# Self-attention projections as three float32r products, and an earlier split of the cross attention's value weights

## The chip, the cores and the metric

The kernel runs as one program on one core of a Trainium2 chip. The metric is the device time of one execution in microseconds. Before the change it is 1516.21 us, the median of three runs (1515.05 to 1517.49).

## The reference

The input x has 8 batches of 64 tokens of width 512, the context 8 batches of 1601 tokens. Three layers follow one another, each added to x: a transformer decoder block, a gated delta rule, and a mixture of experts. The change is in the first one. What it computes there:

```python
x0 = layernorm(x)                              # 512 tokens (8 x 64) of 512
q = einsum('bsd,hde->bhse', x0, Wq1)           # 16 heads of 32
k = einsum('btd,hde->bhte', x0, Wk1)
v = einsum('btd,hde->bhte', x0, Wv1) + bv1
p = softmax(where(tril, q @ k.T / sqrt(32), -inf))
x1 = layernorm(concat_heads(p @ v) + x0, g1, be1)
# then: cross attention of x1 over the context (Wq2, Wk2, Wv2), layernorm,
# FFN 512 -> 2048 -> 512, layernorm; then the delta rule; then the experts
```

## The kernel before

All tokens of the self-attention are held as four tiles of 128 tokens (`NT` = 4), and a width of 512 as four chunks of 128 (`NC` = 4). The eight banks of PSUM are `bank[0]` to `bank[7]`; the profile names the first four `sc`, then `ring` (two banks), `turnbank` and `pv`. Each engine has its own program, written out by hand in one function per stage (`sp_self`, `pool_self`, `dve_self`, `act_self`, `pe_self`), and the engines meet by semaphores alone.

SP's queue issues the loads in the order x, Wq1, Wk1, Wv1 (`w_in[0..2]`), four rows of biases and gains, Wk2, Wv2, two context groups, Wq2. The third context group waits until the second normalisation has written its last tile.

DVE and POOL normalise x into `xa`; meanwhile PE runs small products on an identity to be busy (L343). PE turns `xa` by 16 transposes into banks 0 to 3. DVE copies banks 0 and 1, ACT banks 2 and 3, into `nT`, the turned tokens. After all four copies PE makes the Q projection as 16 float32 products into banks 0 to 3 (a block of 128x128 of the weights is stationary, 512 columns of `nT` move), then the K projection into banks 4 to 7 (L358). The trace has two records for one float32 product. Q and K leave PSUM by DVE (chunks 0 and 1) and ACT (chunks 2 and 3).

Then come per tile t of two batches: `scores(t)` (64 small products, L368), `values(t)` (four float32 products, L374), on DVE `shifted(t)` (mask, maximum, subtraction: L258, L261, L262), on ACT the exponential (L312), on both the copies of the values into `v1` and `v1s` (L225), on PE `turn_probs(t)` (eight transposes, L384) and `outputs(t)` (L399), and on DVE and POOL the second normalisation, `normalised(t)`. All copies of the values must be done before `turn_probs(0)`.

The cross attention already works with split operands. A float32 matrix is written once rounded to float32r (the high part, by ACT) and once as the rest (the low part, a subtraction on DVE or POOL). A product is then three products of float32r: high by high, high by low, low by high (L598 for keys, L608 for values). The weights Wk2 and Wv2 are split during the self-attention: on ACT at L303 and L315, on DVE at L245 and L267, the values' ones behind the first `shifted`. The first two context groups are split there too: ACT's high parts (`act_split`, L555), the second of them behind the last value copies, and POOL's low parts (`pool_split`, L562).

Behind `outputs(3)` PE starts two early projections of the context, turns the normalised tokens (L423), a third early projection, and projects the cross attention's queries in float32 (L431). These parts are not touched.

Of the kernel before, what the change touches and what calls it, by code (L numbers as in the profile page):

```python
# [42 lines left out]
def build(nc, a, out):  # L43
# [11 lines left out]
    def at(name, offset, shape, dt=F32):  # L55
        return nc.alloc_sbuf_tensor_at(name, shape, dt, offset=base + offset)
# [53 lines left out]
    w_in = [at(f"w_in{i}", R + 90112 + 8192 * i, [P, NC, D]) for i in range(3)]  # L110
    nT = at("nT", R + 115744, [P, NC, TOK])
    sa = at("sa", R + 123936, [P, NT, D])
    p1 = at("p1", R + 132128, [P, 2, 1024])
# [114 lines left out]
    def dve_self(dve, link):  # L228
# [17 lines left out]
        for c in (0, 1):  # L246
            dve.wait_ge(sem("self_proj_done"), NC + c + 1)
            dve.tensor_copy(kT1[:, c, :], bank[4 + c]).then_inc(sem("self_qk_copied"), 1)

        nmax16 = nmax[:, :, :].rearrange("p a b -> p (a b)")  # L250

        def shifted(t):
            dve.wait_ge(sem("scores_done"), t + 1)
            if t > 0:
# [12 lines left out]
        dve.tensor_tensor(wv_l[:, :, :], wv2[:, :, :], wv_h[:, :, :].bitcast(F32), ALU.subtract).then_inc(sem("split_low"), 1)  # L267
        values_copies(dve, dve.tensor_copy, 0)
# [26 lines left out]
    def act_self(act):  # L295
        for c in (2, 3):
            act.wait_ge(sem("turned"), 1)
            act.copy(nT[:, c, :], bank[c]).then_inc(sem("turned_copied"), 1)
        for c in (2, 3):
            act.wait_ge(sem("self_proj_done"), c + 1)  # L300
            act.mul(qT1[:, c, :], bank[c], SCALE).then_inc(sem("self_qk_copied"), 1)
        act.wait_ge(sem("kv2_loaded"), 32)
        act.copy(wk_h[:, :, :], wk2[:, :, :]).then_inc(sem("split_high"), 1)  # L303
        for c in (2, 3):
            act.wait_ge(sem("self_proj_done"), NC + c + 1)
            act.copy(kT1[:, c, :], bank[4 + c]).then_inc(sem("self_qk_copied"), 1)

# [5 lines left out]

        act.wait_ge(sem("kv2_loaded"), 32)
        act.copy(wv_h[:, :, :], wv2[:, :, :]).then_inc(sem("split_high"), 1)  # L315
        exponentials(0)
# [28 lines left out]
    def pe_self(pe):  # L345
# [59 lines left out]
        scores(0)  # L405
        pe.wait_ge(sem("matrix2_loaded"), 16)
        values(0)
# [141 lines left out]
    def act_split(act, x):  # L549

        w = GROUPS[LOADS[x][1]][1]
        act.wait_ge(sem(f"ctx_loaded{x % 3}"), 16 * (x // 3 + 1))
        if x >= 2:
            act.wait_ge(sem("job_done"), LAST_JOB[x - 2] + 1)
        act.copy(x_h[x % 2][:, :, 0:w], raw[x % 3][:, :, 0:w]).then_inc(sem("ctx_high"), 1)  # L555
# [684 lines left out]
    def pool_masks(pool, link):  # L1240
# [3 lines left out]
        pool.iota(zint[:, 1, :], pattern=[[1, P]], base=0, channel_multiplier=0).then_inc(sem("indices_ready"), 1)  # L1244
        pool.wait_ge(sem("xor_ready"), 1)
        link(pool.affine_select(out=Z[:, 0, :], in_=Z[:, 0, :], compare_op=ALU.is_gt, fill=0.0, base=0,
# [27 lines left out]
    def dve_xor(dve, link):  # L1274
        dve.wait_ge(sem("indices_ready"), 1)
        link(dve.tensor_tensor(zint[:, 0, :], zint[:, 0, :], zint[:, 1, :], ALU.bitwise_xor))
        link(dve.tensor_copy(Z[:, 0, :], zint[:, 0, :]))
        dve.tensor_copy(Z[:, 1, :], zint[:, 0, :]).then_inc(sem("xor_ready"), 1)

# [60 lines left out]
    def dve_delta(dve, link):  # L1340
# [18 lines left out]
        dve.wait_ge(sem("mix_tanh"), 1)  # L1359
        dve.scalar_tensor_tensor(mixr[:, :], trow[:, :], 1.0, mixr[:, :], ALU.add, ALU.mult).then_inc(sem("mix_silu"), 1)  # L1360
        dve.wait_ge(sem("mix_tanh"), 2)
# [123 lines left out]
    def act_delta(act):  # L1485
# [5 lines left out]
        act.activation(trow[:, :], mixr[:, :], ACT.Tanh, scale=0.5).then_inc(sem("mix_tanh"), 1)  # L1491
        act.wait_ge(sem("mix_silu"), 1)
        act.wait_ge(sem("hbias_ready"), 1)
# [336 lines left out]
    def dve_experts(dve, link):  # L1830
# [33 lines left out]
        dve.wait_ge(sem("margin_exp"), 1)  # L1864
        link(dve.tensor_scalar(rw[:, 0, :], rw[:, 1, :], 1.0, None, ALU.add))
# [222 lines left out]
    def act_experts(act):  # L2088
# [5 lines left out]
        act.wait_ge(sem("margin_ready"), 1)  # L2094
        act.activation(rw[:, 1, :], rw[:, 1, :], ACT.Exp).then_inc(sem("margin_exp"), 1)
        for h in (0, 1):
# [128 lines left out]
```

## Time and profile before

| | |
|---|---|
| median of three runs | 1516.21 us (1515.05 to 1517.49) |
| the profiled execution | 1516.03 us, of which the span of the core's records is 1514.8 us |
| PE matmul busy | 1455.1 us, 96% of the span |
| PE weight load busy | 1066.0 us, 70% |
| DVE / ACT / POOL busy | 746.1 us (49%) / 561.8 us (37%) / 253.1 us (17%) |
| PE's granted clock, mean | 0.984 of full |
| first 60 us | normalisation, projections, first scores and values |
| 60 to 94 us | probabilities, outputs and second normalisation of the four tiles |

The span is the time from the first to the last record of the profile. Busy time is an average over stages with different limits; which work sets the end in a stage is read from the chain of waits, the timeline and the waits themselves. Ends of matmuls are modelled, so the distance from start to start says more of the pace than a record's length.

### The profile page before, as it was taken

Reading aid. Unit: us, or ns where it says so; the run is one execution under the profiler, and the core shown is the slowest. Engines: PE = TensorE matmul, PEld = TensorE weight load, DVE = VectorE, ACT = ScalarE, POOL = GpSimd, SP = SyncE. Lnnn points to the kernel's source line nnn. Section 1 sums busy time; section 2 is a strip of 40 time slices with the busy share of each in tenths; the row PEclk is TensorE's granted clock in tenths of the full one; section 3 lists DMA queues with packets and bytes.
Section 4 is the critical chain, followed back from the end, with each engine's and each line's share of the span. In section 5 each row is a group of like instructions: output and inputs, shape, how many; then the busy total and the mean of one; then the engine's idle time right before and its main releaser. Section 6 shows DMA issues by size and latency. Waiting matters only on the chain.

```text
span 1514.8 us, 30228 instructions
## 1 busy us (share of the span) xinstructions
PE 1455.1 (96%) x12960; PEld 1066.0 (70%) x12960; DVE 746.1 (49%) x1288; ACT 561.8 (37%) x1179; POOL 253.1 (17%) x290
## 2 busy tenths in 40 slices
PE   9799899999999999999999998998989999999998
PEld 5469788888888888888878776786478744444444
DVE  3632232443544544535346466545976544444444
ACT  1323333344343443434444444451523133333332
POOL 1223222212121212121212230602061000000000
PEclk9889999999999999999999999999999999999999
DMA  7012211010101010101011035305100069999992
GB/s 263 2 35 89 67 46 43 22 46 22 47 22 43 26 43 22 47 22 46 22 43 47 24 129 200 105 0 211 39 3 30 32 219 347 347 347 347 348 346 83
DMA packets 85218, 159.97 MB, mean 106 GB/s; under 512 B 4576, under 2 KB 25056, under 8 KB 85088
## 3 DMA queue, kind: packets, MB, share of 16 engines
q1 hardware_dynamic: 85088, 158.06, 29.9%
q8 instruction: 104, 1.70, 0.5%
q14 instruction: 26, 0.21, 0.0%
HBM read 157.00 MB, written 1.05 MB: 104 GB/s over the span
## 4 chain that ended last, share of the span: by engine, by line
PE 88%; DVE 7%; ACT 2%; POOL 2%; issue 1%; DVEq 0%; ACTq 0%; POOLq 0%
PE ring L598 18%; PE ring L608 18%; PE ring L1972 7%; PE turnbank L644 6%; PE pv L2027 6%; PE pv L1972 4%; PE sc L625 4%; PE pv L663 3%; PE sc L1572 3%; PE sc L1140 3%; PE ring L1152 1%; POOL x_l L562 1%; PE sc L2043 1%; PE sc L358 1%; PE sc L431 1%
## 5 line engine op out<-in xcount | busy, mean ns | idle before, releaser
L562 POOL TENSOR_TENSOR x_l<-raw,x_h 128x384 fp32r<-128x384 f32 (+1 forms) x160 | 162.4, 1047 | 696.6 <-ACT x_h L555 696.4
L598 PE MATMUL ring<-x_h,wk_h 128*128 128x384 f32 (+1 forms) x512 | 186.9, 365 | 5.5 <-POOL x_l L562 5.5
L608 PE MATMUL ring<-wv_h,x_h 128*128 128x512 f32 (+2 forms) x520 | 191.4, 368 | 0.0
L752 ACT ACTIVATE prob<-sc,nm 128x384 f32<-128x384 f32 (+1 forms) x256 | 154.0, 612 | 98.7 <-DVE nm L846 56.5
L608 PE MATMUL ring<-wv_h,x_l 128*128 128x512 f32 (+2 forms) x520 | 181.6, 349 | 0.0
L608 PE MATMUL ring<-wv_l,x_h 128*128 128x512 f32 (+2 forms) x520 | 181.0, 348 | 0.0
L841 DVE TENSOR_REDUCE nm<-sc 128x2 f32<-128x898 f32 (+1 forms) x128 | 128.0, 1021 | 102.4 <-PE sc L625 102.4
L598 PE MATMUL ring<-x_h,wk_l 128*128 128x384 f32 (+1 forms) x512 | 177.2, 346 | 0.0
L598 PE MATMUL ring<-x_l,wk_h 128*128 128x384 f32 (+1 forms) x512 | 176.9, 346 | 0.0
L644 PE MATMUL turnbank<-ident,prob 128*128 128x128 f32 x880 | 137.0, 278 | 12.9 <-DVE pT L832 7.1
L832 DVE COPY pT<-turnbank 128x512 f32<-128x512 f32 x126 | 86.7, 688 | 101.6 <-PE turnbank L644 101.2
L644 PEld LDWEIGHTS turnbank<-ident,prob 128*128 128x128 f32 x880 | 103.1, 141 | 28.3 <-issue 9.2
L598 PEld LDWEIGHTS ring<-x_h,wk_h 128*128 128x128 f32 x512 | 97.6, 191 | 30.9 <-issue 29.2
L608 PEld LDWEIGHTS ring<-wv_h,x_h 128*128 128x128 f32 (+1 forms) x520 | 96.4, 185 | 27.6 <-issue 16.6
L1972 PE MATMUL ring<-w_raw,disp 128*64 128x512 f32 (+1 forms) x640 | 115.0, 596 | 0.0
L608 PEld LDWEIGHTS ring<-wv_h,x_l 128*128 128x128 f32 (+1 forms) x520 | 96.3, 185 | 14.7
L608 PEld LDWEIGHTS ring<-wv_l,x_h 128*128 128x128 f32 (+1 forms) x520 | 96.7, 186 | 11.4 <-issue 0.2
L598 PEld LDWEIGHTS ring<-x_l,wk_h 128*128 128x128 f32 x512 | 97.7, 191 | 1.6
L598 PEld LDWEIGHTS ring<-x_h,wk_l 128*128 128x128 f32 x512 | 97.3, 190 | 1.8
L742 ACT COPY pT<-turnbank 128x512 f32<-128x512 f32 x94 | 55.1, 586 | 96.7 <-PE turnbank L644 96.1
L825 DVE COPY v<-ring 128x512 f32<-128x512 f32 (+3 forms) x65 | 38.0, 584 | 106.1 <-PE ring L608 106.1
L825 DVE COPY kT<-ring 128x384 f32<-128x384 f32 (+1 forms) x64 | 36.7, 574 | 99.5 <-PE ring L598 99.3
(475 smaller groups left out, 2324.6 us busy)
## 6 DMA issues: line engine op xcount, KB each, us to landing
w_raw<-in_ew SPq DMA_DIRECT2D x96, 1024.0 KB, 11.1
raw<-in_ctxT SPq DMA_DIRECT2D x30, 768.0 KB, 4.3
raw<-in_ctxT SPq DMA_DIRECT2D x10, 900.0 KB, 4.7
wf1b<-in_wf SPq DMA_DIRECT2D x1, 2560.0 KB, 10.6
wf2b<-in_wf SPq DMA_DIRECT2D x1, 2560.0 KB, 16.8
wf1a<-in_wf SPq DMA_DIRECT2D x1, 1536.0 KB, 9.4
wf2a<-in_wf SPq DMA_DIRECT2D x1, 1536.0 KB, 12.8
xin<-in_x SPq DMA_DIRECT2D x1, 1024.0 KB, 5.7
```

Source lines behind the costliest of these rows:

```text
L562: pool.tensor_tensor(x_l[x % 3][:, c, 0:w], raw[x % 3][:, c, 0:w], x_h[x % 2][:, c, 0:w].bitcast(F32), ALU.subtract)\
L598: m = pe.matmul(ring[k % 2][:, 0:w], wt[:, c, e:e + P], xt[:, c, 0:w], start=c == 0 and n == 0, stop=c == NC - 1 and n == 2)
L608: m = pe.matmul(ring[k % 2][0:rows, 0:cols.stop - cols.start], xt[:, c, t1:t1 + rows], wt[:, c, cols], start=c == 0 and n == 0, stop=c == ...
L625: m = pe.matmul(sc[S * j:S * j + S, i, FIRST[r]:FIRST[r] + w], qT[rows, c, b * S:(b + 1) * S], kT[b % 2][rows, c, BASES[r][j]:BASES[r][j] ...
L644: m = pe.transpose(turned_bank(i)[0:w, s * P:(s + 1) * P], prob[:, head, t0:t0 + w], ident[:, :])
L742: act.copy(dst, src).then_inc(sem("turned_a"), 1)
L752: act.activation(prob[:, i, 0:WIDTHS[r]], sc[:, i, score_columns(r)], ACT.Exp, bias=nm[:, b % 2, r, h:h + 1], accum_out=psum[:, b % 2, r, ...
L825: dve.tensor_copy(dst, src).then_inc(sem("job_copied_v"), 1)
L832: dve.tensor_copy(dst, src).then_inc(sem("turned_v"), 1)
L841: ins = dve.tensor_reduce(new, sc[:, 2 * i:2 * i + 2, score_columns(r)], AX.X, ALU.max, negate=True)
L1972: k = pe.matmul(out, disp[:, c, columns], w_raw[n % NSLOT][:, c, :], start=c == 0, stop=c == NC - 1)
L2027: k = pe.matmul(down_bank[0:CAP, :], ht[:, 4 * q + f, :], wt[:, f, :], start=q == 0 and f == 0 and i == 0, stop=q == 3 and f == 3 and i == 2)
```

## The change

The self-attention's three projections are made of three float32r products each, where they were float32 products. For that, ACT writes high parts of Wq1 and Wk1 before it takes the turned tokens out of PSUM, then the high part of all four chunks of the tokens (`n1_h`, in the place of `nT`), then that of Wv1. DVE writes the low parts: of the tokens, straight from PSUM (`n1_l`), and of the three matrices, in place over the loaded weights. The order on PE for Q is: all high by high, chunk of the tokens by chunk; then high weights by low tokens; then low weights by high tokens, output by output. K and V are made output by output with the three kinds side by side. Q now goes to banks 4 to 7 and K to banks 0 to 3. The high parts lie in places that are used later (`s1` and `pT1`, `p1`, `sa`), which gives DVE's first `shifted` and ACT's second context split a further semaphore wait each.

The cross attention's value weights are split right behind its key weights, on ACT and on DVE ahead of the copies of the self-attention's K, where they were split around the first softmax pass.

Three semaphores of later stages are replaced by further counts on neighbouring ones, with no other effect on the order.

```diff
@@ dve_self
-        for c in (0, 1):
-            dve.wait_ge(sem("turned"), 1)
-            dve.tensor_copy(nT[:, c, :], bank[c]).then_inc(sem("turned_copied"), 1)
+        def weights_low(i):
+            dve.wait_ge(sem("w1_high"), i + 1)
+            dve.tensor_tensor(w1_lo[i][:, :, :], w_in[i][:, :, :], w1_hi[i][:, :, :].bitcast(F32), ALU.subtract)\
+               .then_inc(sem("w1_low"), 1)
+
+        for c in range(NC):
+            dve.wait_ge(sem("n1_high"), c + 1)
+            dve.tensor_tensor(n1_l[:, c, :], bank[c], n1_h[:, c, :].bitcast(F32), ALU.subtract).then_inc(sem("turned_copied"), 1)
+        weights_low(0)
+        weights_low(1)
         dve.wait_ge(sem("rows_loaded"), 64)
         dve.wait_ge(sem("normed"), NT)
         link(dve.tensor_tensor(xa[:, :, :], xa[:, :, :], over_tiles(bv1[:, :]), ALU.add))
         for c in (0, 1):
             dve.wait_ge(sem("self_proj_done"), c + 1)
-            dve.tensor_scalar(qT1[:, c, :], bank[c], SCALE, None, ALU.mult).then_inc(sem("self_qk_copied"), 1)
+            dve.tensor_scalar(qT1[:, c, :], bank[4 + c], SCALE, None, ALU.mult).then_inc(sem("self_qk_copied"), 1)
+        weights_low(2)
         dve.wait_ge(sem("split_high"), 1)
         dve.tensor_tensor(wk_l[:, :, :], wk2[:, :, :], wk_h[:, :, :].bitcast(F32), ALU.subtract).then_inc(sem("split_low"), 1)
+        dve.wait_ge(sem("split_high"), 2)
+        dve.tensor_tensor(wv_l[:, :, :], wv2[:, :, :], wv_h[:, :, :].bitcast(F32), ALU.subtract).then_inc(sem("split_low"), 1)
...
         shifted(0)
-        dve.wait_ge(sem("split_high"), 2)
-        dve.tensor_tensor(wv_l[:, :, :], wv2[:, :, :], wv_h[:, :, :].bitcast(F32), ALU.subtract).then_inc(sem("split_low"), 1)
         values_copies(dve, dve.tensor_copy, 0)
@@ act_self
-        for c in (2, 3):
+        def weights_high(i):
+            act.wait_ge(sem(f"matrix{i}_loaded"), 16)
+            act.copy(w1_hi[i][:, :, :], w_in[i][:, :, :]).then_inc(sem("w1_high"), 1)
+
+        weights_high(0)
+        weights_high(1)
+        for c in range(NC):
             act.wait_ge(sem("turned"), 1)
-            act.copy(nT[:, c, :], bank[c]).then_inc(sem("turned_copied"), 1)
+            act.copy(n1_h[:, c, :], bank[c]).then_inc(sem("n1_high"), 1)
+        weights_high(2)
         for c in (2, 3):
             act.wait_ge(sem("self_proj_done"), c + 1)
-            act.mul(qT1[:, c, :], bank[c], SCALE).then_inc(sem("self_qk_copied"), 1)
+            act.mul(qT1[:, c, :], bank[4 + c], SCALE).then_inc(sem("self_qk_copied"), 1)
         act.wait_ge(sem("kv2_loaded"), 32)
         act.copy(wk_h[:, :, :], wk2[:, :, :]).then_inc(sem("split_high"), 1)
+        act.copy(wv_h[:, :, :], wv2[:, :, :]).then_inc(sem("split_high"), 1)
@@ pe_self
-        pe.wait_ge(sem("turned_copied"), 4)
-        for i, b0 in enumerate((0, 4)):
-            pe.wait_ge(sem(f"matrix{i}_loaded"), 16)
+        pe.wait_ge(sem("w1_high"), 1)
+        for c in range(NC):
+            pe.wait_ge(sem("n1_high"), c + 1)
             for j in range(NC):
-                for c in range(NC):
-                    m = pe.matmul(bank[b0 + j], w_in[i][:, c, j * P:(j + 1) * P], nT[:, c, :], start=c == 0, stop=c == NC - 1)
-                m.then_inc(sem("self_proj_done"), 1)
+                pe.matmul(bank[4 + j], block_of(w1_hi[0], j, c), n1_h[:, c, :], start=c == 0, stop=False)
+        for c in range(NC):
+            pe.wait_ge(sem("turned_copied"), c + 1)
+            for j in range(NC):
+                pe.matmul(bank[4 + j], block_of(w1_hi[0], j, c), n1_l[:, c, :], start=False, stop=False)
+        pe.wait_ge(sem("w1_low"), 1)
+        for j in range(NC):
+            for c in range(NC):
+                m = pe.matmul(bank[4 + j], block_of(w1_lo[0], j, c), n1_h[:, c, :], start=False, stop=c == NC - 1)
+            m.then_inc(sem("self_proj_done"), 1)
+        pe.wait_ge(sem("w1_low"), 2)
+        for j in range(NC):
+            for c in range(NC):
+                for n, (w, x) in enumerate(((w1_hi[1], n1_h), (w1_hi[1], n1_l), (w1_lo[1], n1_h))):
+                    m = pe.matmul(bank[j], block_of(w, j, c), x[:, c, :], start=c == 0 and n == 0, stop=c == NC - 1 and n == 2)
+            m.then_inc(sem("self_proj_done"), 1)
...
         def values(t):
             for c in range(NC):
-                m = pe.matmul(bank[4 + t], nT[:, c, t * P:(t + 1) * P], w_in[2][:, c, :], start=c == 0, stop=c == NC - 1)
+                for n, (x, w) in enumerate(((n1_h, w1_hi[2]), (n1_h, w1_lo[2]), (n1_l, w1_hi[2]))):
+                    m = pe.matmul(bank[4 + t], x[:, c, t * P:(t + 1) * P], w[:, c, :], start=c == 0 and n == 0,
+                                  stop=c == NC - 1 and n == 2)
```

## Rows read from the trace of the kernel before

**Rows 1.** The page's chain that ended last, by engine.
```profile
PE 88%; DVE 7%; ACT 2%; POOL 2%; issue 1%; DVEq 0%; ACTq 0%; POOLq 0%
```

**Rows 2.** Waits of SP's queue: line, what it waited for, us, times, longest.
```profile
SPq L542 <- DVE xa L181: 68.1, 1, 68.1
```

**Rows 3.** Chain and timeline up to 61 us: start us, us, what.
```profile
13.87 14.00 PE sc L358 x32
...
41.64 0.59 ACT kT L306
...
43.19 7.06 PE ring L374 x16
...
60.14 1.11 PE L384 MATMUL ring<-ident,p 128*128 128x128 f32 x8 [1.98 <-ACT v1s L225]
```

**Rows 4.** Chain in the cross attention, runs of 24 float32r products: L598 384, L608 512 columns.
```profile
185.43 5.13 PE ring L598 x24
...
214.89 5.50 PE ring L608 x24
220.82 4.19 PE ring L598 x24
```

**Rows 5.** Timeline of ACT, 10 to 61 us; idle before in brackets.
```profile
12.52 1.07 ACT L298 COPY nT<-sc 128x512 f32<-128x512 f32 x2 [10.45 <-PE sc L351]
...
28.40 1.89 ACT L303 CAST wk_h<-wk 128x2048 fp32r<-128x2048 f32 x1
...
55.01 1.06 ACT L312 ACTIVATE p<-s 128x1024 f32<-128x1024 f32 x1 [2.92 <-DVE s L262]
55.97 1.45 ACT L555 CAST x_h<-raw 128x1536 fp32r<-128x1536 f32 x1
58.20 0.59 ACT L225 COPY v<-pv 128x512 f32<-128x512 f32 x1 [0.77 <-PE pv L374]
```

**Rows 6.** Timeline of DVE, 10 to 91 us.
```profile
30.32 2.29 DVE L245 TENSOR_TENSOR wk_l<-wk,wk_h 128x2048 fp32r<-128x2048 f32 x1 [6.94 <-ACT wk_h L303]
32.53 0.68 DVE L248 COPY kT<-ring 128x512 f32<-128x512 f32 x1
...
49.80 1.41 DVE L225 COPY v1s<-ring 64x512 f32<-64x512 f32 x2
...
53.75 1.22 DVE L262 TENSOR_TENSOR s<-s,nmax 128x1024 f32<-128x1024 f32 x1
...
65.02 1.50 DVE L262 TENSOR_TENSOR s<-s,nmax 128x1024 f32<-128x1024 f32 x1
...
90.16 0.75 DVE L181 SCALAR_TENSOR_TENSOR xa<-sa,rstd,be 128x512 f32<-128x512 f32 x1 [0.82 <-POOL rstd L169]
```

**Rows 7.** SP's issues (start us, us), and loads by issue: KB, us to landing.
```profile
1.83 0.50 SPq L193 DMA_DIRECT2D w_in<-in_wk  x1
...
8.19 3.28 SPq L197 DMA_DIRECT2D wv<-in_wv  x1
...
w_in<-in_wq SPq DMA_DIRECT2D x1, 1024.0 KB, 7.9
w_in<-in_wk SPq DMA_DIRECT2D x1, 1024.0 KB, 10.1
...
wv<-in_wv SPq DMA_DIRECT2D x1, 1024.0 KB, 18.2
```

**Rows 8.** POOL, the chain behind 84 us, and half-microsecond windows: busy per engine, then PEclk.
```profile
57.58 7.86 POOL L562 TENSOR_TENSOR x_l<-raw,x_h 128x384 fp32r<-128x384 f32 x8 [44.16 <-ACT x_h L555]
...
84.40 6.21 PE ring L598 x24
90.61 1.75 PE sc L423 x16
...
61.00:61.50 0.50, 0.50 (x26) 0.33 (x32) 0.00 (x0) 0.50 (x2) 0.44 (x1) 0.52 0.00 0
...
88.00:88.50 0.50, 0.50 (x3) 0.50 (x3) 0.47 (x2) 0.00 (x0) 0.00 (x0) 0.67 0.00 0
```

More of the change, by code:

```diff
@@ L111, in build @@
     nT = at("nT", R + 115744, [P, NC, TOK])
+    w1_lo = [at(f"w1_lo{i}", R + 90112 + 8192 * i, [P, NC, D], F32R) for i in range(3)]
+    w1_hi = [at(f"w1_hi{i}", R + place, [P, NC, D], F32R) for i, place in enumerate((188992, 132128, 123936))]
+    n1_h = at("n1_h", R + 115744, [P, NC, TOK], F32R)
+    n1_l = at("n1_l", R + 81920, [P, NC, TOK], F32R)
     sa = at("sa", R + 123936, [P, NT, D])
@@ L242, in dve_self @@
             dve.wait_ge(sem("self_proj_done"), c + 1)
-            dve.tensor_scalar(qT1[:, c, :], bank[c], SCALE, None, ALU.mult).then_inc(sem("self_qk_copied"), 1)
+            dve.tensor_scalar(qT1[:, c, :], bank[4 + c], SCALE, None, ALU.mult).then_inc(sem("self_qk_copied"), 1)
+        weights_low(2)
         dve.wait_ge(sem("split_high"), 1)
         dve.tensor_tensor(wk_l[:, :, :], wk2[:, :, :], wk_h[:, :, :].bitcast(F32), ALU.subtract).then_inc(sem("split_low"), 1)
+        dve.wait_ge(sem("split_high"), 2)
+        dve.tensor_tensor(wv_l[:, :, :], wv2[:, :, :], wv_h[:, :, :].bitcast(F32), ALU.subtract).then_inc(sem("split_low"), 1)
         for c in (0, 1):
             dve.wait_ge(sem("self_proj_done"), NC + c + 1)
-            dve.tensor_copy(kT1[:, c, :], bank[4 + c]).then_inc(sem("self_qk_copied"), 1)
+            dve.tensor_copy(kT1[:, c, :], bank[c]).then_inc(sem("self_qk_copied"), 1)
         nmax16 = nmax[:, :, :].rearrange("p a b -> p (a b)")
@@ L253, in shifted @@
             dve.wait_ge(sem("scores_done"), t + 1)
+            if t == 0:
+                dve.wait_ge(sem("self_proj_done"), NC)
             if t > 0:
@@ L295, in act_self @@
     def act_self(act):
-        for c in (2, 3):
+        def weights_high(i):
[4 more added lines that the diff above has]
+        for c in range(NC):
             act.wait_ge(sem("turned"), 1)
-            act.copy(nT[:, c, :], bank[c]).then_inc(sem("turned_copied"), 1)
+            act.copy(n1_h[:, c, :], bank[c]).then_inc(sem("n1_high"), 1)
+        weights_high(2)
         for c in (2, 3):
             act.wait_ge(sem("self_proj_done"), c + 1)
-            act.mul(qT1[:, c, :], bank[c], SCALE).then_inc(sem("self_qk_copied"), 1)
+            act.mul(qT1[:, c, :], bank[4 + c], SCALE).then_inc(sem("self_qk_copied"), 1)
         act.wait_ge(sem("kv2_loaded"), 32)
         act.copy(wk_h[:, :, :], wk2[:, :, :]).then_inc(sem("split_high"), 1)
+        act.copy(wv_h[:, :, :], wv2[:, :, :]).then_inc(sem("split_high"), 1)
         for c in (2, 3):
             act.wait_ge(sem("self_proj_done"), NC + c + 1)
-            act.copy(kT1[:, c, :], bank[4 + c]).then_inc(sem("self_qk_copied"), 1)
+            act.copy(kT1[:, c, :], bank[c]).then_inc(sem("self_qk_copied"), 1)
         def exponentials(t):
@@ L312, in exponentials @@
             act.activation(p1[:, t % 2, :], s1[:, :], ACT.Exp).then_inc(sem("p1_ready"), 1)
-        act.wait_ge(sem("kv2_loaded"), 32)
-        act.copy(wv_h[:, :, :], wv2[:, :, :]).then_inc(sem("split_high"), 1)
         exponentials(0)
@@ L352, in pe_self, with block_of @@
         m.then_inc(sem("turned"), 1)
-        pe.wait_ge(sem("turned_copied"), 4)
-        for i, b0 in enumerate((0, 4)):
-            pe.wait_ge(sem(f"matrix{i}_loaded"), 16)
-            for j in range(NC):
-                for c in range(NC):
-                    m = pe.matmul(bank[b0 + j], w_in[i][:, c, j * P:(j + 1) * P], nT[:, c, :], start=c == 0, stop=c == NC - 1)
-                m.then_inc(sem("self_proj_done"), 1)
+        def block_of(w, j, c):
+            return w[:, c, j * P:(j + 1) * P]
+        pe.wait_ge(sem("w1_high"), 1)
+        for c in range(NC):
+            pe.wait_ge(sem("n1_high"), c + 1)
+            for j in range(NC):
+                pe.matmul(bank[4 + j], block_of(w1_hi[0], j, c), n1_h[:, c, :], start=c == 0, stop=False)
[14 more added lines that the diff above has]
+            m.then_inc(sem("self_proj_done"), 1)
         def scores(t):
@@ L405, in pe_self @@
         scores(0)
-        pe.wait_ge(sem("matrix2_loaded"), 16)
+        pe.wait_ge(sem("w1_low"), 3)
         values(0)
@@ L552, in act_split @@
         act.wait_ge(sem(f"ctx_loaded{x % 3}"), 16 * (x // 3 + 1))
+        if x == 1:
+            act.wait_ge(sem("self_proj_done"), 2 * NC + NT)
         if x >= 2:
@@ L1244, in pool_masks @@
         pool.iota(zint[:, 1, :], pattern=[[1, P]], base=0, channel_multiplier=0).then_inc(sem("indices_ready"), 1)
-        pool.wait_ge(sem("xor_ready"), 1)
+        pool.wait_ge(sem("indices_ready"), 2)
         link(pool.affine_select(out=Z[:, 0, :], in_=Z[:, 0, :], compare_op=ALU.is_gt, fill=0.0, base=0,
@@ L1277, in dve_xor @@
         link(dve.tensor_copy(Z[:, 0, :], zint[:, 0, :]))
-        dve.tensor_copy(Z[:, 1, :], zint[:, 0, :]).then_inc(sem("xor_ready"), 1)
+        dve.tensor_copy(Z[:, 1, :], zint[:, 0, :]).then_inc(sem("indices_ready"), 1)
     MASK1, IDENT = len(LEVELS), len(LEVELS) + 1
@@ L1359, in dve_delta @@
         dve.wait_ge(sem("mix_tanh"), 1)
-        dve.scalar_tensor_tensor(mixr[:, :], trow[:, :], 1.0, mixr[:, :], ALU.add, ALU.mult).then_inc(sem("mix_silu"), 1)
+        dve.scalar_tensor_tensor(mixr[:, :], trow[:, :], 1.0, mixr[:, :], ALU.add, ALU.mult).then_inc(sem("mix_conv"), 1)
         dve.wait_ge(sem("mix_tanh"), 2)
@@ L1491, in act_delta @@
         act.activation(trow[:, :], mixr[:, :], ACT.Tanh, scale=0.5).then_inc(sem("mix_tanh"), 1)
-        act.wait_ge(sem("mix_silu"), 1)
+        act.wait_ge(sem("mix_conv"), 2)
         act.wait_ge(sem("hbias_ready"), 1)
@@ L1863, in dve_experts @@
                                   over_width(pos[:, t, e], CAP), ALU.is_equal).then_inc(sem("slots_ready"), 1)
-        dve.wait_ge(sem("margin_exp"), 1)
+        dve.wait_ge(sem("margin_ready"), 2)
         link(dve.tensor_scalar(rw[:, 0, :], rw[:, 1, :], 1.0, None, ALU.add))
@@ L2094, in act_experts @@
         act.wait_ge(sem("margin_ready"), 1)
-        act.activation(rw[:, 1, :], rw[:, 1, :], ACT.Exp).then_inc(sem("margin_exp"), 1)
+        act.activation(rw[:, 1, :], rw[:, 1, :], ACT.Exp).then_inc(sem("margin_ready"), 1)
         for h in (0, 1):
```

## The prediction

> **What bounds the kernel now.** I read the page's chain of waits first. It runs on PE for 88% of the span [rows 1], so the question is which stretches of it the change touches and whether anything behind them is tied to a clock time instead of to earlier work. The queue's own waits answer the second part: after its first two context loads SP stands still for 68.1 us on the second normalisation's last tile, and its later waits are all for PE or DVE results of the stage before [rows 2]. So the cross attention, the delta rule and the experts start from where the self-attention ends. What is won ahead of that normalisation moves the end by as much, unless something in between takes it back.
>
> Then the chain in order of time, from 0 to 61 us [rows 3]. PE begins the Q projection at 13.87, ACT copies the last K bank from 41.64 to 42.23 and the scores start right behind, the value projections of tiles 0 and 1 take 7.06, and the first turn of the probabilities starts at 60.14, after PE has been idle 1.98 us for ACT's last copies of the values. From there to 90.91, the end of the last normalisation [rows 6], DVE works almost without a gap and PE stands idle in between: that stretch has DVE's length, and it moves as a block.
>
> **The products.** A projection has 16 blocks of 128x128 against 512 columns. As float32 the 64 PE records of Q and K take 41.64 - 13.87 = 27.8 us with the last drain. The new form is 48 float32r products a matrix. Their price is in the cross attention, where 24 such products with 512 columns take 5.50 us, 0.229 us each [rows 4]. For Q and K that is 96 x 0.229 = 22.0 us and some 0.3 of drain, so 5.5 us less. For two value tiles, 24 x 0.229 = 5.5 us plus the 0.2 us by which the old 7.06 exceeds 16 steps of its own pace: 1.4 us less, and again 1.4 for the other two. The other 112 products run in one bank after another like these rows; the first 32 of Q change the bank at each product, and no row shows that with this shape. Bounds: the quickest runs of 24 keep to one pace, so nothing below 0.229; the dearest run of 24 key products took 5.13 where its like took 4.19 [rows 4], 22% more, which on 32 products is 1.6 us. I take no extra, because these rows of 24 hold a change of bank in their middle and are at the same pace as the others.
>
> **The head.** Before the first product ACT now makes two high parts and then the first of four turned copies. The matrices of Q and K are issued at 1.3 and 1.83 and land 7.9 and 10.1 us later [rows 7], so at 9.2 and 11.9 (the issue of Wq1 is the row of Wk1's, half a microsecond earlier). One high part costs 1.89 us (the cast of the cross keys has the same shape), one copy of 128x512 out of PSUM 0.54 to 0.60 (two took 1.07) [rows 5]. ACT: 9.2 to 11.1, then it waits for Wk1, 11.9 to 13.8; copy 0 to 14.45. PE starts at 14.5 instead of 13.87: 0.6 us lost. The copies come each 0.54 and feed four products, 0.92 us of PE, so PE doesn't wait again. DVE's low parts of x come 0.6 to 0.7 us behind each copy (nearest rows: 0.68 for a copy of this shape, 2.29 / 4 = 0.57 for a subtraction [rows 6]); all four are there by 17, and PE wants them at 14.5 + 16 x 0.229 = 18.2. The low part of Wq1 (2.29) is done at 19.3, PE wants it at 21.8; that of Wk1 at 21.6, wanted at 25.5. All of it lies beside PE. If ACT had to wait for Wk1 longer, each microsecond of that would move the start by one.
>
> **The moved splits.** ACT: Wv1 high after the copies (to 18.0), q copies at 24.6 and 25.5, cross keys and values high from the landing of both (8.19 + 18.2 = 26.4 [rows 7]) to 30.2. DVE: xa plus bias to 23.9, q copies to 25.2, Wv1 low to 27.5, the two cross low parts 28.3 to 33.0, then the K copies of banks 0 and 1 at 33.0 to 34.4. PE is not done with K before 36.5, and the next thing PE needs is ACT's copy of bank 3 at 36.8 to 37.4. So the value split in front of the K copies costs nothing; that cover is 3 us wide. It also takes one subtraction (2.29) from DVE and one cast (1.89) from ACT behind the scores, where both had time. The context's second split waits for the value projections, which ACT's order gives already. Three semaphores become further counts of others: nothing is added to a wait.
>
> **The sum up to the probabilities.** Scores 0 come 5.5 - 0.6 = 4.9 us earlier, at 37.3. Scores 1, behind two value tiles, 4.9 + 1.4 = 6.3 earlier. DVE is free for both (copies of tile 0, 0.68 + 1.41, fit between). Its three passes per tile (1.22 each) release the second exponential, before at 55.01 [rows 5]: now at 48.7. ACT goes on with the context's first high part (1.45) and is ready for the last value copies 2.4 us after that, at 51.15. PE would have tile 3 at 50.5, 7.7 earlier; before, ACT waited 0.77 us for PE there [rows 5], now PE's result waits for ACT. So 6.3 + 0.77 us, by the unrounded terms (6.22 + 0.77) 7.0 us, are won at this point, and 0.6 us of PE's saving stays unused. The first turn starts at 53.1. Behind it nothing of the work is changed: 7.0 us in all. The profiled execution took 1516.03 with a span of 1514.8 and is 0.2 below the median of the three, so 1509.0 on its own scale and **1509.2** on the median's.
>
> One thing can nibble at this. POOL's eight subtractions on the context (7.86 us from 57.58 [rows 8]) now start some 0.8 us later relative to the first turn, so they reach further into DVE's pass over tile 2. The trace has such a meeting: DVE's last pass at 65.02 took 1.50 instead of 1.22 [rows 6], beside POOL's last one. The bounds are 0 and 0.28 more for each of three passes, 0.8 us; I take 0, since the one meeting on record already stands in the old stretch, and keep 0.8 for the range.
>
> The Trainium skill, SBUF — State Buffer, section "Who interferes with whom", says that a DVE instruction with two SBUF inputs and a GpSimd instruction that reads SBUF exclude each other for a whole instruction. By that rule the added DVE subtractions of weights would be at risk as well, but POOL is idle for the 44 us ahead of the context's split [rows 8]; for the pass at 65.02 the 0.28 us agree in direction and are less than a whole POOL instruction of 1 us.
>
> **The rivals.**
> 1. *The clock falls at the head.* PE ended its transposes at 12.5 [rows 5] and was idle 1.4 us; with the change it is 1.9 to 2.0. From 58.2 to 60.14 PE was idle 1.98 us [rows 3], and at 61.0 the granted clock fell from full to half (2.4 to 1.2 GHz) [rows 8]. Under the steady stream that starts at 84.40 it came back at 88.3: these 24 key products took 6.21 us [rows 8] where their like took 4.19 [rows 4], 2.0 us lost. The same here gives 1511.2; if the first turn (1.11 [rows 3]) also runs at half, 1.1 more, 1512.3. For it: the idle time is as long as the one that was followed by a fall. Against it: 1.4 us was not.
> 2. *The clock is kinder behind.* The 24 early products at 84.40 ran mostly at half and end at 90.61. At full they end 2 us earlier, but the last four of the 16 transposes still wait for the normalisation at 90.91 and take about 0.45 of the 1.75 us [rows 8], so they end at 91.5 instead of 92.36, at most 0.9 us earlier: 1508.3.
> 3. *The saving is lost to feeding.* If Wk1's transfer or ACT's casts come 4 us later than in the rows, or bank changes cost 0.03 us for each product, the head and the stream give 3 us or less: 1513.2 to 1516. For it: nothing ties the start to PE any more, it hangs on one transfer. Against it: the transfers ahead of it are the same ones.
> 4. *The other side: the clock doesn't come back under float32r.* Of the 6.21 us at 84.40 the 3.9 up to 88.3 were at half and lost 2.0, so a microsecond at half does the work of 0.49 at full [rows 4, 8], and a product of 512 columns takes 0.23 more. All 144 at half: 1509.2 + 33 = 1542. From 30 products at half on (7.0 / 0.23) the kernel is slower than before. Against it: at 88.3 the clock did come back in exactly such a stream.
>
> **How the numbers follow.** Forecast 0.62, with its own range of 1507.9 to 1510.8 (0.8 for POOL, 0.5 for the casts, 0.3 for the repeated runs' scatter); rival 1: 0.17, rival 2: 0.05, rival 3: 0.10, rival 4: 0.06. What a measurement can tell from no change is 0.2%, 3.0 us, so faster means below 1513.2: the forecast and rivals 1 and 2, 0.84; same 0.10; slower 0.06. Range 1506.8 to 1512.8: it leaves out rival 4, most of rival 3, and little below, where nothing in the rows gives over 1 us more.
>
> **What would show it.** PE's first product at 14.5; scores 0 at 37.3, the first turn at 53.1 with ACT, not PE, as its releaser and no wait of ACT ahead of the last value copies; 0.229 us from product to product; the stretch from the first turn to the end of the last normalisation as long as before, 90.91 - 60.14 = 30.8 us. From there on each stage should start 7 us earlier. A first product later than 15, a pace over 0.24, or a granted clock of half between 14 and 50 would show it wrong at that term; a gap of PE behind Q (low parts late) would show the DVE schedule wrong.

## The result and the profile after

The changed kernel takes 1509.47 us (median of six runs, 1507.71 to 1511.07), the kernel before 1515.43 (six runs, 1515.05 to 1517.49). The ratio is 0.9956 with a 95% interval of 0.9946 to 0.9966, so some 6.7 us or 0.44% faster (5.2 to 8.2); the two medians are 6.0 apart. The prediction was 1509.2, with a range of 1506.8 to 1512.8. The profiled execution took 1510.31.

The page after: the span, PE's busy time, and the chain by engine. PE has 48 matmul records more than before and is busy 1.7 us less; the chain is PE's as before [rows 1].

```profile
span 1509.1 us, 30335 instructions
...
PE 1453.4 (96%) x13008; PEld 1081.5 (72%) x13008; DVE 754.0 (50%) x1293; ACT 567.5 (38%) x1184; POOL 254.5 (17%) x290
...
PE 88%; DVE 6%; ACT 2%; POOL 2%; issue 1%; DMA 1%; SPq 0%; DVEq 0%; ACTq 0%
```

The chain of the changed kernel in order of time, up to the cross query projection (start us, us, what). It answers to [rows 3] and [rows 8].

```profile
1.83 10.06 DMA w_in<-in_wk
11.91 1.90 ACT w_hi L312
13.81 0.49 ACT n_h L318
...
25.86 11.14 PE sc L394 x48
37.03 0.59 ACT kT L328
37.66 0.91 PE sc L404 x53
38.58 5.76 PE ring L411 x24
...
48.99 1.06 ACT p L334
50.05 0.95 ACT x_h L595
51.00 0.32 issue
51.31 0.58 ACT v L229
...
53.24 1.06 PE ring L422 x8
...
77.26 6.65 PE ring L638 x24
83.90 1.75 PE sc L461 x16
...
87.08 13.10 PE sc L469 x30
```

The reader is to see three things. The chain begins with a transfer now: Wk1's, then its cast, then one turned copy, then PE. Where it ran through PE's value products to 58 us before, it now goes from DVE's second pass over the exponential and the context cast on ACT to the value copies. And from the first turn at 53.24 on it has the old length: 30.7 us to the turning of the normalised tokens (83.90), 30.5 before [rows 3, 8].

The timelines of ACT, DVE and POOL in the changed kernel (idle before in brackets), which answer to [rows 5, 6 and 8]:

```profile
9.20 1.91 ACT L312 CAST w_hi<-w_in 128x2048 fp32r<-128x2048 f32 x1 [7.13 <-DMA w_in<-in_wq]
11.91 1.90 ACT L312 CAST w_hi<-w_in 128x2048 fp32r<-128x2048 f32 x1 [0.80 <-DMA w_in<-in_wk]
13.71 2.04 ACT L318 CAST n_h<-sc 128x512 fp32r<-128x512 f32 x4
...
51.31 0.58 ACT L229 COPY v<-pv 128x512 f32<-128x512 f32 x1
```
```profile
14.32 2.48 DVE L246 TENSOR_TENSOR n_l<-sc,n_h 128x512 fp32r<-128x512 f32 x4 [2.58 <-ACT n_h L318]
16.73 4.48 DVE L241 TENSOR_TENSOR w_lo<-w_in,w_hi 128x2048 fp32r<-128x2048 f32 x2
...
55.31 1.22 DVE L274 TENSOR_TENSOR s<-sc,mask 128x1024 f32<-128x1024 f32 x1 [4.32 <-PE sc L404]
56.57 1.22 DVE L277 TENSOR_REDUCE nmax<-s 128x16 f32<-128x1024 f32 x1
57.82 1.56 DVE L278 TENSOR_TENSOR s<-s,nmax 128x1024 f32<-128x1024 f32 x1
...
83.02 0.75 DVE L185 SCALAR_TENSOR_TENSOR xa<-sa,rstd,be 128x512 f32<-128x512 f32 x1 [0.82 <-POOL rstd L173]
...
51.55 8.69 POOL L602 TENSOR_TENSOR x_l<-raw,x_h 128x384 fp32r<-128x384 f32 x8 [38.16 <-ACT x_h L595]
```

The last value copy's row has no bracket: ACT no longer waits for PE there (0.77 us before). DVE's low parts are done at 16.8 and 21.2, ahead of PE's need.

**Where the lead is, and where it gets blurred.** The start times of the same work in both traces give the lead over the kernel before, in us. The marks are the first turn of the probabilities, the cross query projection, the last output product of the cross attention (936 us before), and the last write of the result. The profile of the kernel before is the zero of the table:

| kernel | first turn | cross query projection | end of the cross attention | last write |
|---|---|---|---|---|
| changed | 6.9 | 6.7 | 6.7 | 5.7 |
| changed, once more | 6.9 | 7.8 | 9.6 | 8.5 |
| value split back | 3.7 | 3.8 | 5.7 | 4.8 |
| value split back, once more | 4.1 | 4.0 | 5.6 | 4.3 |
| before with the value split moved | 0.1 | 0.8 | 2.6 | 1.6 |
| V in float32 | 4.4 | 5.1 | 7.1 | 6.0 |
| Wk1's high part later | 7.7 | 7.6 | 9.1 | 7.9 |
| early context split | 7.0 | 6.8 | 6.8 | 6.5 |
| both and shared copies | 8.6 | 9.7 | 9.6 | 9.2 |
| the same, filled | 8.8 | 9.7 | 11.3 | 10.2 |
| longer idle head | 2.7 | 2.6 | 4.1 | 2.9 |

The two profiles of the changed kernel agree to 0.1 us at the first turn and are 2.8 us apart at the last write. All of that opens between the first turn and the end of the cross attention, where nothing is changed, and it opens in two steps: 1.1 us ahead of the cross query projection and 1.6 us late in the cross attention. In between, from 208 to 833 us by the times of the kernel before, the same product keeps its lead to 0.02 us in every profile of the table.

The second step is one stretch at half the granted clock. Windows of 20 us around it, first in the changed kernel, then in its second profile (window, length, busy per engine, PEclk, DMA share, GB/s):

```profile
870.00:890.00 20.00, 17.26 (x188) 14.31 (x187) 13.29 (x24) 8.08 (x19) 7.74 (x8) 0.91 0.57 206
...
940.00:1200.00 260.00, 245.93 (x2034) 187.14 (x2033) 165.31 (x316) 92.15 (x180) 71.50 (x90) 0.95 0.18 61
```
```profile
870.00:890.00 20.00, 17.25 (x240) 14.69 (x239) 15.66 (x28) 8.92 (x25) 7.76 (x8) 1.00 0.57 206
...
940.00:1200.00 260.00, 245.66 (x2052) 187.35 (x2051) 162.27 (x314) 92.06 (x180) 70.69 (x90) 0.96 0.17 57
```

The kernel before has such a stretch at the same work (0.91 as well), and so have the early context split and the shared copies: the lead of these two and of the first profile changes by 0.1 us at most from 875 us to the end of the cross attention. The other eight profiles have none there, and each gains 1.5 us. So the table's third column says more of the clock than of the edits. The same holds from 940 to 1200 us, where the kernel before had a mean clock of 0.98: the two profiles near it (0.98 and 0.97, the early context split and the shared copies) lose 0.3 and 0.4 us of their lead behind the cross attention, the nine at 0.95 and 0.96 lose 0.9 to 1.2, also the one with the old projections (2.6 to 1.6). A time at the end can't tell effects of 1 us apart in these experiments; the marks ahead of 60 us can, and I read them first.

### The profile page after: what moved, and what is told of

Same layout as the page of the kernel before. It is cut to its first block, busy times and chain, and to the rows that moved or that the text cites. A ratio compares the mean times of both kernels' runs of the same rounds, so it can differ in the third digit from the quotient of the medians.

```text
span 1509.1 us, 30335 instructions
## 1 busy us (share of the span) xinstructions
PE 1453.4 (96%) x13008; PEld 1081.5 (72%) x13008; DVE 754.0 (50%) x1293; ACT 567.5 (38%) x1184; POOL 254.5 (17%) x290
## 4 chain that ended last, share of the span: by engine, by line
PE 88%; DVE 6%; ACT 2%; POOL 2%; issue 1%; DMA 1%; SPq 0%; DVEq 0%; ACTq 0%
PE ring L638 19%; PE ring L648 18%; PE ring L2012 8%; PE turnbank L684 6%; PE pv L2067 6%; PE pv L2012 4%; PE sc L665 4%; PE pv L703 3%; PE sc L1612 3%; PE sc L1180 3%; PE ring L1192 1%; POOL x_l L602 1%; PE sc L2083 1%; PE sc L469 1%; PE sc L1651 1%
```

## The experiments

All edits are against the changed kernel unless it is said otherwise. Ratios are to the kernel before on the same chip, with 95% intervals.

**The changed kernel once more.**

> The changed kernel once more, on the chip of the following three. Theory: first turn of the probabilities at 53.2 us and the wait-free part up to there reproduced within 0.2 us; 6.7 us ahead of the kernel before up to 930 us. Theory A for the rest (the granted clock in the serial stages behind 940 us scatters from run to run): this run's lead at the end differs from its lead at 930 us by some other amount between -1.5 and +1.5 us. Rival (the change itself costs 1 us behind 940 us): again a lead of 5.7 at the end.

1510.71 us, ratio 0.9960 (0.9947 to 0.9974). First turn at 53.26. The lead is 6.9 at the first turn and 8.5 at the last write, where the first profile had 6.9 and 5.7. Theory A put the scatter at the wrong place: behind the cross attention this run loses 1.1 us, nearly what the first one lost (1.0), as the rival had it. But the kernel before with only the value split moved loses 1.0 there too, so the loss isn't the projections'. The scatter of 2.8 us between the two runs arose ahead of 930 us.

**The value split back in its place.**

```diff
         dve.tensor_tensor(wk_l[:, :, :], wk2[:, :, :], wk_h[:, :, :].bitcast(F32), ALU.subtract).then_inc(sem("split_low"), 1)
-        dve.wait_ge(sem("split_high"), 2)
-        dve.tensor_tensor(wv_l[:, :, :], wv2[:, :, :], wv_h[:, :, :].bitcast(F32), ALU.subtract).then_inc(sem("split_low"), 1)
...
         shifted(0)
+        dve.wait_ge(sem("split_high"), 2)
+        dve.tensor_tensor(wv_l[:, :, :], wv2[:, :, :], wv_h[:, :, :].bitcast(F32), ALU.subtract).then_inc(sem("split_low"), 1)
         values_copies(dve, dve.tensor_copy, 0)
...
         act.copy(wk_h[:, :, :], wk2[:, :, :]).then_inc(sem("split_high"), 1)
-        act.copy(wv_h[:, :, :], wv2[:, :, :]).then_inc(sem("split_high"), 1)
...
+        act.copy(wv_h[:, :, :], wv2[:, :, :]).then_inc(sem("split_high"), 1)
         exponentials(0)
```

> The changed kernel with the split of the cross attention's value weights back where it was, around the first softmax pass. Theory A (the move is needed once the value projections are fast): DVE's subtraction of 2.28 us stands again ahead of the copies of value tile 0, and the second softmax pass starts at 46.7 instead of 45.2; the first turn comes at 54.7 instead of 53.2, 1.5 us slower than the changed kernel, a lead of 5.2 over the kernel before. Rival (the prediction's account, in which the move is only free): no difference, first turn at 53.2.

1511.82 us, ratio 0.9972 (0.9961 to 0.9984). DVE's timeline in this kernel:

```profile
40.37 1.22 DVE L272 TENSOR_TENSOR s<-sc,mask 128x1024 f32<-128x1024 f32 x1 [6.46 <-PE sc L404]
...
44.02 2.28 DVE L281 TENSOR_TENSOR wv_l<-wv,wv_h 128x2048 fp32r<-128x2048 f32 x1
...
48.38 1.23 DVE L272 TENSOR_TENSOR s<-sc,mask 128x1024 f32<-128x1024 f32 x1
```

From DVE's first pass to its second it is 48.38 - 40.37 = 8.0 us here and 45.21 - 38.61 = 6.6 us in the changed kernel, and the row of 48.38 has no idle time ahead of it: DVE, not PE's scores, sets its start. In the changed kernel DVE is idle for 0.8 us there, so the 2.28 us cost 1.4. The first turn comes at 56.40, 3.2 us later than in the changed kernel, twice as much as that. The other 1.75 us are there before, at scores 0 (39.41 for 37.66): 0.2 because the first product came later (14.65 for 14.44), 1.5 by the clock. Its PE at the head, and its windows there (PEclk after the busy times):

```profile
10.50 2.18 PE L371 MATMUL sc<-ident,xa 128*128 128x128 f32 x16 [0.96 <-DVE xa L178]
14.65 1.00 PE L380 MATMUL ring<-n_h,w_hi 128*128 128x512 f32 x2 [1.97 <-ACT n_h L318]
15.45 0.63 PE L380 MATMUL turnbank<-n_h,w_hi 128*128 128x512 f32 x1
```
```profile
14.00:15.00 1.00, 0.34 (x1) 0.30 (x2) 0.46 (x1) 1.00 (x4) 0.00 (x0) 0.94 1.07 307
15.00:16.00 1.00, 1.00 (x4) 0.79 (x3) 1.00 (x3) 1.00 (x3) 0.00 (x0) 0.50 1.13 264
...
18.00:19.00 1.00, 1.00 (x5) 0.86 (x4) 1.00 (x1) 0.00 (x0) 0.00 (x0) 0.85 1.08 324
```

Here rival 1 of the prediction happened: PE was idle 1.97 us, the same as in the changed kernel (1.98), and this time the granted clock fell to half, from 14.9 to 18.3 us by these windows, while the products went by at one in 0.43 us. It came back under the stream of float32r products. From the first product to scores 0 it took 24.76 us instead of 23.23, so the fall cost 1.5 us; the price in the prediction was 2.0.

The idle time ahead of the first product was the same, the one ahead of the transposes was not: here PE waited 0.96 us for DVE, because its products on the identity had ended at 9.54, while in the changed kernel they lasted until the transposes:

```profile
10.55 1.91 PE L371 MATMUL sc<-ident,xa 128*128 128x128 f32 x16
```

> The kernel with the value split back in its old place, looked at once more, because in its first profile the granted clock fell at the head and hid part of the difference. Theory: without a fall, scores 0 at 37.7, second softmax pass 9.0 us behind the scores instead of 7.5, first turn at 54.7. With a fall again: everything 1.75 us later. Rival (the delay of the first profile was not the split's): first turn at 53.2.

One run, 1511.69 us beside 1516.08. The clock fell again at the same place, and again PE had been idle ahead of the transposes (0.30 us). From the first product (14.29) to scores 0 it took 24.76 us once more. Second pass 48.02 - 40.01 = 8.0 us behind the first, first turn at 56.05, 2.8 us later than in the changed kernel: 1.5 by the clock, 1.4 by the split, less 0.1 by the earlier start. The rival is out. The edit moves work only behind 28 us, so it doesn't give a reason for a fall at 15; that both falls are in profiles of this kernel may be chance.

**The value split moved in the kernel before.** The same two moves, nothing else.

> The kernel before with nothing but the value split moved ahead of the copies of K. Theory A (there the second softmax pass waits for PE's scores, and DVE gets free only just in time): no change, first turn at 60.1, 0 to 0.3 us. Rival (DVE's 2.28 us come off the chain by themselves): up to 1.5 us faster.

1514.95 us, ratio 0.9994 (0.9985 to 1.0003). First turn at 60.04 (60.14 before). DVE's second pass:

```profile
51.04 1.22 DVE L260 TENSOR_TENSOR s<-sc,mask 128x1024 f32<-128x1024 f32 x1 [2.13 <-PE sc L367]
```

DVE now has 2.13 us in hand ahead of the second pass and can't use them, because the scores behind two float32 value tiles come no earlier. The same move is worth nothing alone and 1.4 us behind the faster products.

**V in float32.**

```diff
-                for n, (x, w) in enumerate(((n1_h, w1_hi[2]), (n1_h, w1_lo[2]), (n1_l, w1_hi[2]))):
-                    m = pe.matmul(bank[4 + t], x[:, c, t * P:(t + 1) * P], w[:, c, :], ...)
+                m = pe.matmul(bank[4 + t], n1_h[:, c, t * P:(t + 1) * P].bitcast(F32), w_in[2][:, c, :], start=c == 0, stop=c == NC - 1)
...
-        weights_low(2)
-        weights_high(2)
```

> The changed kernel with V projected in float32 from the high part of the tokens and the loaded Wv1 (the tokens' low part is left out of V), without Wv1's split. Theory A (PE's saving on the value tiles is worth what it takes off until ACT becomes the releaser): scores 0 at 37.7 as in the changed kernel, PE ends value tile 3 at 53.6, last value copies until 55.4, first turn at 55.5, 2.3 us slower than the changed kernel, a lead of 4.6. Rival (ACT's and DVE's order bound this stretch anyway): first turn at 53.2 to 53.8.

1510.43 us, ratio 0.9965 (0.9952 to 0.9979). ACT and PE:

```profile
53.81 0.59 ACT L229 COPY v<-pv 128x512 f32<-128x512 f32 x1 [0.88 <-PE pv L408]
...
55.75 1.06 PE L418 MATMUL ring<-ident,p 128*128 128x128 f32 x8 [1.97 <-ACT v1s L229]
```

First turn at 55.75 for 53.24, with ACT waiting 0.88 us for PE again: 2.5 us, of which 0.2 were there at scores 0 (37.89 for 37.66). The expected 2.3 was right. With the 0.2 us of late start taken out, Q and K in the new form bring 4.6 us with the move of the split, V 2.3 more. The medians of the two kernels don't show it, with intervals of over 3 us.

**Wk1's high part behind the turned copies.**

```diff
         weights_high(0)
-        weights_high(1)
         for c in range(NC):
             act.wait_ge(sem("turned"), 1)
             act.copy(n1_h[:, c, :], bank[c]).then_inc(sem("n1_high"), 1)
+        weights_high(1)
         weights_high(2)
```

> The changed kernel with ACT's high part of Wk1 behind the four turned copies, not ahead of them. Theory A (PE's start hangs on Wk1's landing at 11.9 and the 1.9 us cast behind it): the first turned copy is made at 12.5, the first product starts at 13.15 instead of 14.44, Wk1's low part is done by 20 and wanted at 24, first turn at 52.0 instead of 53.2: 1.3 us faster than the changed kernel. PE is idle 0.7 us at the head instead of 2.0, so the granted clock doesn't fall there. Rival (ACT or DVE late for the K columns or for the cross splits): a gap of PE behind Q, or the first turn at 53.2 all the same.

1508.38 us, ratio 0.9953 (0.9939 to 0.9966). ACT and PE at the head:

```profile
12.86 2.06 ACT L317 CAST n_h<-sc 128x512 fp32r<-128x512 f32 x4 [1.40 <-PE sc L371]
...
13.59 0.70 PE L380 MATMUL ring<-n_h,w_hi 128*128 128x512 f32 x2 [0.77 <-ACT n_h L317]
```

The wait is now for PE's transposes, as expected; the first product is at 13.59 and not 13.15, because x itself landed 0.36 us later in this execution (6.85 for 6.49). The lead at the first turn grows from 6.9 to 7.7, and the first turn stands 0.85 us earlier, as much as the first product. The time at the end can't be told from the changed kernel's.

**The context's first high part early.**

```diff
+        act_split(act, 0)
         exponentials(0)
         values_copies(act, act.copy, 1)
         exponentials(1)
-        act_split(act, 0)
         values_copies(act, act.copy, 3)
```

> The changed kernel with the first context group's high part made on ACT behind the copies of K, where ACT is idle for 4.8 us, instead of between the second exponential and the last value copies. Theory A (ACT is the releaser of the first turn by 0.4 us): last value copies start at 50.95 when PE is done instead of 51.31, first turn at 52.9, 0.35 us faster. Rival (POOL's subtractions now meet DVE's first softmax pass, as they met the third with 1.56 for 1.22 us): 0.3 to 0.8 us lost there, first turn at 53.2 to 53.6, no gain.

1509.14 us, ratio 0.9957 (0.9943 to 0.9970). Rows of ACT and DVE, then the chain at the first turn:

```profile
51.20 0.58 ACT L229 COPY v<-pv 128x512 f32<-128x512 f32 x1 [0.90 <-PE pv L411]
...
41.35 2.05 DVE L278 TENSOR_TENSOR s<-s,nmax 128x1024 f32<-128x1024 f32 x1
```
```profile
53.14 1.06 PE ring L422 x8
```

Theory A holds. ACT waits 0.90 us for PE again ahead of the last value copies. DVE's third pass for tile 0 does meet POOL's subtractions, as the rival said, and takes 2.05 us for 1.22; but the 0.8 us that DVE has in hand ahead of its second tile take it up, and nothing is lost at the first turn. Everything in this execution started 0.2 us late (Wk1 landed at 12.12 for 11.91), so the first turn at 53.14 means 0.3 us won from the order. It doesn't show in the time.

**Both, and the last copies shared between ACT and DVE.**

```diff
-        values_copies(act, act.copy, 3)
+        values_half(act, act.copy, 3, 0)          # partitions 0 to 63: into v1 and v1s
...
         values_copies(dve, dve.tensor_copy, 2)
+        values_half(dve, dve.tensor_copy, 3, S)   # partitions 64 to 127: into v1 and v1s
```

> Both edits above, and the last value tile's copies shared: ACT takes the lower 64 partitions, DVE, idle there for 4 us, the upper ones. Theory A: first product at 13.15, PE done with the values at 49.6, copies done at 51.1, first turn at 51.2 instead of 53.2: 2.0 us faster than the changed kernel, a lead over the kernel before of 8.9 at the first turn. Rival (DVE's stretch behind gives it back): the start of the cross query projection stays within 1.3 us of the changed kernel's 87.1.

1506.41 us (1505.25 to 1507.78), ratio 0.9937 (0.9924 to 0.9951): 9.5 us faster than the kernel before by the ratio. It was not run beside the changed kernel; by the two ratios it is about 3 us faster than that. The chain:

```profile
51.51 1.06 PE ring L430 x8
...
82.03 0.66 PE sc L469 x4
82.69 1.43 PE ring L656 x12
84.12 13.95 PE sc L477 x32
```

The first turn is at 51.51, 1.7 us earlier, of 2.0 expected: the first product came 0.16 us later than expected (13.31), and DVE's two half copies ended at 51.36, 0.3 us behind ACT's. The cross query projection starts 3.0 us earlier than in the changed kernel's first profile, more than was won ahead, and 1.8 us earlier than in its second. The 1.1 us between the two are rival 2 of the prediction: in this execution the clock was back at full when the early products began (74.5), PE was done early, and only the last four transposes waited for the normalisation (0.66 us in the chain, where the changed kernel has all 16 for 1.75). From the first turn to the cross queries it takes 32.6 us instead of 33.8; the changed kernel's second profile, in which the clock came back at 79.4, 2.2 us into the early products, has 32.6 as well. The expectation's rival is out: the start isn't within 1.3 us of 87.1.

**The same, with the idle times filled.** 6 products on the identity ahead of the first turn, 20 behind the turn of tile 2.

> The kernel with the shared copies, and products on the identity in two places where PE is idle: 6 ahead of the first turn, 20 between the turn of tile 2 and its outputs (their results are overwritten). Theory A (behind the first turn DVE sets the length, PE's clock little): the granted clock stays full from 50 to 85 us, the 24 early products take 4.2 instead of 6.2 to 6.7 us, and the cross query projection starts 0.6 to 0.9 us earlier than without them. Rival (the fillers stand in the way of the turns): DVE's stretch gets longer by up to 1 us and nothing is won.

1506.35 us, ratio 0.9944 (0.9930 to 0.9957). First turn at 51.38, cross query projection:

```profile
84.05 6.24 PE sc L482 x14
```

84.05 - 51.38 = 32.7 us, the same to 0.1 us as without fillers, since both executions had the full clock under the early products. So the fillers do no harm, and whether they help is open: this pair can't say it. The clock wasn't full throughout either; from 60 to 65 us its mean was 0.57 in spite of the first fillers. The expectation was wrong there.

**A longer idle time at the head.** The high parts of all three matrices ahead of the turned copies.

> The changed kernel with the high parts of all three matrices ahead of the turned copies, so that PE is idle for about 4.9 us at the head instead of 2.0. Theory (an idle PE there puts the granted clock at risk, and the steady stream of float32r products brings it back): Wv1 lands at 14.9, first product at 17.4, the clock is at half for a stretch that begins before or soon after it and back at full within 4 us of the stream's start; each microsecond at half costs half a microsecond. First turn 2.9 us later than in the changed kernel by the start, and up to 2 more by the clock. Rival (the clock stays at half under float32r): half until 40 us and a first turn beyond 70.

One run, 1513.12 us beside 1516.08. PE at the head, and the windows with the granted clock:

```profile
17.26 1.19 PE L380 MATMUL ring<-n_h,w_hi 128*128 128x512 f32 x2 [4.64 <-ACT n_h L319]
```
```profile
16.00:18.00 2.00, 0.74 (x2) 0.67 (x3) 0.85 (x2) 2.00 (x5) 0.00 (x0) 0.70 1.01 332
18.00:20.00 2.00, 2.00 (x7) 1.52 (x6) 2.00 (x4) 0.58 (x2) 0.00 (x0) 0.50 1.04 376
20.00:22.00 2.00, 2.00 (x10) 1.65 (x9) 2.00 (x2) 0.00 (x0) 0.00 (x0) 0.95 1.05 401
```

PE was idle for 4.64 us. By the windows the clock fell at 16.8, 4.2 us into that idle time and 0.5 us before the first product, and was back at 20.2, 2.9 us into the stream. The first turn is at 57.43, 4.2 us later than in the changed kernel: 2.8 by the start (17.26 for 14.44), 1.3 by the clock (24.57 us from the first product to scores 0 instead of 23.23). With the two falls above it speaks against rival 4, a clock that stays low under float32r: it came back each time.

## Why the prediction was right

The forecast holds in its size and in its steps up to the first turn; one judgement in it was wrong without harm to the sum. That the median came within 0.3 us of it is in part luck: the six runs spread over 3.4 us, and the forecast had no term for what spreads them.

- *The products.* Expected 0.229 us each, with no extra for Q's changes of bank. K's 48 take 11.14 us by the chain, 0.232 each, and Q's first 32, with a new bank each, go from 14.44 to 21.98 in 0.236 each, a slow first one included. So the change of bank costs nothing that can be seen. The slightly higher pace (0.4 us over 96 products) made scores 0 come at 37.66 and not 37.3.
- *The head.* PE's start was forecast at 14.5 and came at 14.44, through the very chain named: Wk1's landing (11.89), the cast, one copy. Wk1 landed 0.2 us later at most in the other kernels with this head, so rival 3, a late transfer or dear changes of bank, didn't happen. All low parts were early enough; no gap of PE stands between the kinds of products.
- *The hand-over to ACT.* The first turn was forecast at 53.1 and came at 53.24, released by ACT, which waited for nothing ahead of the last copies. V in float32 moved it to 55.75 and turned the wait round again.
- *The moved split.* "Costs nothing" was right. But the prediction took its effect as none, and priced scores 1 at 6.3 us earlier with "DVE is free". DVE was free only because the split was gone: with it in the old place the second pass starts 1.4 us later. The 6.9 us are thus 5.5 from the products and 1.4 from the move, and the move alone is worth nothing (ratio 0.9994). The sum was right because it was made for the new order; the account of the parts was not.
- *POOL against DVE.* Bounds 0 to 0.8 us, taken as 0. DVE's pass took 1.56 us where it had 1.50 [rows 6]; 0.06 us. With the split early it took 2.05, at a place where DVE had the time. The rule of the Trainium skill named in the prediction (SBUF — State Buffer, "Who interferes with whom") fits the direction: DVE's third pass has two SBUF inputs, POOL's subtraction reads SBUF, and the loss of 0.83 us stays below one whole POOL instruction of 1 us. DVE's first two passes, with one SBUF input each, took 1.22 us beside the same subtractions (55.31 and 56.57), which agrees too.
- *Rival 1, the clock at the head.* It was given 0.17. In the kernels with this head, 1.7 to 2.0 us of idle PE, it happened in two profiles of six (the two with the split back), and cost 1.5 us both times; in the three profiles of kernels with the high part of Wk1 later and 0.8 us of idle time it didn't happen. The changed kernel's own two profiles were without it. The prediction looked at the idle time behind the transposes alone. The record shows a second difference: in the two that fell PE had been idle ahead of the transposes too (0.96 and 0.30 us), in the four that didn't it had not. That this decides isn't shown; 0.95 us there and 0.8 behind (Wk1's high part later), and 0.78 and 1.4 (the kernel before with the split moved), were not followed by a fall. The runs spread over 3.4 us (1507.7 to 1511.1), which fits a few stretches at half of 1.5 us each, here or in the cross attention, but the runs without a profile can't be asked.
- *Behind the first turn.* "Moves as a block" held to 0.2 us as far as the cross queries in the first profile. The block has give by the clock, as rival 2 said: 33.8 us with the early products at half, 32.6 with most of them at full, 0.3 us more than the 0.9 that it was given. DVE's stretch, from the first turn to the end of the last normalisation, was 30.5 us (83.77 - 53.24) for the 30.8 forecast. In the four profiles whose first turn met the half clock (1.64 to 1.94 us for 1.06: both with the split back, Wk1's high part later, the longer idle head) it was 31.5; rival 1 had priced that at 1.1. The lead at the last write is off the lead at the cross queries by 1.0 us less to 1.0 us more, which the forecast had no term for.

## What to carry to other kernels

When one engine's work gets shorter, go down the other engines' orders at that place and ask which instruction was hidden only by the old length: here 2.28 us of DVE, free before, cost 1.4 us behind the faster products, and the same move was worthless with the old ones. Copies whose data is there should stand ahead of casts that wait for a transfer (0.85 us at the first turn here). Where products on an identity keep PE busy, their number is fixed and their time is not: look in the profile whether they last until the real work. Whether that saves the clock isn't shown here. Where repeated runs scatter by 3 us, compare the start times of unchanged work just behind the edit, and the median only for the sum.

## What the runs showed of the hardware

- The same idle time of PE, 1.97 and 1.98 us behind the same transposes, was followed by a fall of the granted clock to half in one execution and not in the other. Of six executions with 1.7 to 2.0 us it fell in two, of three with 0.8 us in none, after 4.64 us in the one tried. The two that fell had 0.96 and 0.30 us of idle time ahead of the transposes as well. A fall at the head cost 1.3 to 1.5 us, with a stream that took 0.43 us a product at half and 0.233 at full; a stretch at half late in the cross attention cost 1.5.
- The 56 records of products on the identity at the start took 7.9 to 9.4 us, the less the earlier the granted clock came to full (4.4 to 7.7 us), and in four of twelve executions they ended 0.3 to 1.0 us before the transposes could start.
- A pass of DVE over two SBUF tiles took 1.22 us alone and 1.39 to 2.06 us beside POOL's subtractions; passes with one SBUF input stayed at 1.22. POOL's four subtractions took 4.92 instead of 3.87 us in the worst of these, and all of that is one subtraction of 2.0 us for 1.0.
